# Query rows placed through DRAM, second-half scores grouped, weight splits shared with ScalarE in a two-block token mixer on eight cores

## Chip, cores and metric

One Trainium2 chip; the same program runs on its 8 cores, each on one element of the batch, and the cores do not talk to each other. The time is the device time of the slowest core in microseconds. Engines: TensorE (PE; its weight loads are PEld), VectorE (DVE), ScalarE (ACT), GpSimd (POOL), and SyncE (SP), which here only issues DMAs.

## The reference

Per core, x and ctx are 256 x 1024, all in f32. Block 0 is a linear attention over channels with a low-rank key projection and an MLP, gated; then a square linear map, gated. Block 1 is a head-wise softmax attention, gated, then an int8-style quantized gated MLP. LN is a LayerNorm over the last axis (1024).

```
y   = LN(x)                                        # channels 256, positions 1024
q   = Wq y + bq ;  k = v = (Wk ctx + bk) proj      # proj: 1024 -> 128
msg = softmax(q_h^T k_h / 4) v_h                   # 16 heads of 16 channels
h   = relu(bn(W1 [y ; Wm msg + bm] + b1))          # 512 channels
x   = x + g0 (W2 h + b2)
x   = x + g1' (LN(x) @ identity.T)                 # 1024 x 1024, a given matrix
x   = x + g0' linear_attention(LN(x), ctx, ctx)    # 8 heads of 32
x   = x + g1'' down(clip(silu(gate(q8)) * up(q8))) # weights gate, up, down: 1024 x 512
```

## The kernel before, in words

The program is written by hand for each engine; semaphores tie the engines together. TensorE follows one list, `pe_order()` (L56): each entry names a piece of work and the PSUM bank that it fills. A piece begins with `claim`, which waits until the bank's previous content has been read; another engine begins with `filled`, which waits until the bank is full. TensorE executes the list strictly in order, so one piece that cannot start holds all behind it.

Attention works in four stages z = 2h + g: h is the half of the positions (512 each), g a group of four head pairs p. For a pair, `query_parts` (L871) on VectorE splits the scaled queries in two f16 parts (`QHL`), and `select` (L404), two matmuls with 0/1 matrices, lays them out as rows of the stacked operand `QS`: high part, low part, high part again, so that one f16 matmul against the stacked keys `KE` gives an f32-like product. ScalarE or VectorE copies each select result from PSUM to `QS` (`place_queries`, L625 and L956). `maxima` (L413) computes scores with positions on the partitions; VectorE takes the row maxima (L953). `shift_parts` turns four pairs' maxima into two f16 parts, `turn` (L425) transposes them, ScalarE copies them (L640), and SP's `shifts` (L287) moves them by four small DMAs into spare rows of `QS`, where they act as the softmax shift. `score` (L434) then gives the shifted scores with keys on the partitions; ScalarE's `exps` (L651) writes them to `PT`, which holds two stages. `weigh` (L440) makes the sums and the messages; VectorE's `messages` (L970) divides (a reciprocal L973, a product L976). `layer1` is the part of W1 that takes y, `layer1_message` the part that takes the messages; x0 to x3 and m0 to m3 are their blocks for a half; `relu` (L657) reads them; `layer2` (L475) follows, and `residual` (L978) adds it.

Four weights are split into f16 high and low parts on the chip: identity, gate, up, down. For each, ScalarE's `weight_rows` (L701) takes row bounds of the raw f32 data as it lands, VectorE's `weight_bound` and TensorE's `w_sums` combine them, `weight_unit` (L1074) makes a power-of-two scale, and `weight_parts` (L1093) writes a high part (L1102) and a low part (L1104) for each lot of 1024 columns: eight lots of the identity, four of each other weight. The parts of gate, up and down (4 KB a lot and partition) are written into the buffer `BIG`, one slot ahead of the raw data, where `KE`, `QS` and `PT` lay before. So the loads of the raw data on POOL's DMA queue (L1284 to L1311) wait for those to be done with.

Before `shifts`, SP's queue holds all early loads; among them seven that are needed late: `SMALL` (four broadcast vectors and `BO`), `W1A` and `W2T` (2,368 KB). `keep_warm` entries are dummy matmuls.

From `xt` on, the token stage: `normed`, `xt`, `copy_x`, the `identity` matmuls (two parts of each operand), `exp_q` and `attend` (block 1's attention), then quantization, gate, up, down for the two tiles t = 0, 1.

## Time and profile before

| | |
|---|---|
| time, median of 3 runs | 210.88 us (210.83 to 211.16) |
| profiled execution, its own time | 211.82 us |
| its span, slowest core (core 1) | 210.0 us (all cores: 206.1 to 210.0) |
| busy: TensorE, weight loads | 186.9 us (89%), 102.9 us (49%) |
| busy: VectorE, ScalarE, POOL | 156.1 us (74%), 97.0 us (46%), 26.3 us (13%) |
| DMA queue of POOL, of SP | 11.53 MB, 8.06 MB |
| chain that ended last | PE 47%, DVE 16%, ACT 6%, issue 3% of the span |

The span runs from the first to the last instruction of a core; the execution's own time has some launch and end around it. Busy shares are means over stages with different limits. The chain is followed back from the last instruction to what released it.

### The profile page before, as it was taken

What the parts mean: (1) busy time and instruction counts of PE and PEld (TensorE: products, weight loads), DVE (VectorE), ACT (ScalarE), POOL (GpSimd) and SP (SyncE); (2) the same over time, 40 slices, a digit from 0 to 9 for tenths busy, and PEclk for the clock granted to TensorE, in tenths of its full rate; (3) what the DMA queues carried; (4) which work ended last, traced back from release to release, by engine and by line L of the source; (5) the groups of instructions that cost most, each with busy time, mean ns of one, the idle gap of its engine ahead of it and who ended that gap; (6) DMA issues with size and microseconds to landing.
All of it is one profiled execution on the core that took longest, in us unless ns stands there. A gap on an engine that the chain in (4) does not pass through costs nothing.

```text
span 210.0 us, 2886 instructions; the slowest of 8 cores (206.1 to 210.0 us)
## 1 busy us (share of the span) xinstructions
PE 186.9 (89%) x1074; PEld 102.9 (49%) x1074; DVE 156.1 (74%) x279; ACT 97.0 (46%) x139; POOL 26.3 (13%) x33
## 2 busy tenths in 40 slices
PE   8979799999898897799999989899999888868872
PEld 8866335587443233334334434454568686434330
DVE  0045789865797770799699798979978778698984
ACT  2002753753896758536226741660540655683110
POOL 3001000087010100000501001100000331600000
PEclk9999999999999999999999999999999979999999
...
GB/s 112 185 391 319 197 265 60 3 3 25 179 102 284 59 361 2 0 3 0 12 298 336 316 239 2 0 0 3 0 0 3 0 3 0 0 0 0 2 56 147
DMA packets 6703, 20.84 MB, mean 99 GB/s; under 512 B 737, under 2 KB 1058, under 8 KB 6690
## 3 DMA queue, kind: packets, MB, share of 16 engines
q0 software_dynamic: 2976, 11.53, 16.9%
q1 hardware_dynamic: 3282, 8.06, 12.5%
q10 hardware_dynamic: 432, 1.07, 1.9%
...
q14 instruction: 4, 0.03, 0.0%
...
## 4 chain that ended last, share of the span: by engine, by line
PE 47%; DVE 16%; ACT 6%; issue 3%; POOL 0%; DVEq 0%; ACTq 0%
PE bank L308 47%; DVE NMAX L953 2%; DVE BIG L1104 2%; DVE SUMS L973 2%; DVE BIG L1102 1%; ACT QHL L701 1%; ACT QT L604 1%; DVE H L1125 1%; DVE H L1129 1%; DVE AM L1131 1%; ACT EXPS L686 1%; DVE BIG L958 1%; ACT QHL L688 1%; ACT BIG L651 1%; ACT QHL L713 1%
## 5 line engine op out<-in xcount | busy, mean ns | idle before, releaser
L953 DVE TENSOR_REDUCE NMAX<-bank 128x4 f32<-128x512 f32 x32 | 20.4, 683 | 5.6 <-PE bank L308 5.5
L651 ACT ACTIVATE BIG<-bank,SCALE 128x512 f32<-128x512 f32 x32 | 20.1, 681 | 7.5 <-PE bank L308 7.4
L308 PE MATMUL bank<-EARLY,XN 128*128 128x512 f16 x96 | 21.5, 379 | 0.3 <-ACT XN L667 0.3
L308 PE MATMUL bank<-BIG 128*128 128x256 f16 (+1 forms) x96 | 19.2, 310 | 2.0 <-DVE KV L926 0.6
L973 DVE RECIPROCAL SUMS<-bank 128x512 f32<-128x512 f32 x4 | 13.4, 3356 | 4.6 <-PE bank L308 4.6
L308 PE MATMUL bank<-ONES 128*128 128x128 f32 x108 | 15.8, 314 | 1.0 <-POOL ONES L1268 1.0
L1104 DVE SCALAR_TENSOR_TENSOR BIG<-BIG,WUP 128x1024 f16<-128x1024 f32 x12 | 15.3, 1275 | 1.6 <-ACT BIG L707 1.3
L308 PE MATMUL bank<-BIG,QT 128*128 128x512 f16 x64 | 14.5, 379 | 2.2 <-ACT QT L604 2.2
L308 PEld LDWEIGHTS bank<-ONES 128*128 128x128 f32 x108 | 15.2, 227 | 1.8 <-POOL ONES L1268 1.0
L701 ACT ACTIVATE QHL<-BIG 128x2048 bf16<-128x2048 f32 x6 | 11.4, 1906 | 9.4 <-DMA BIG<-in_wg_t 9.4
L308 PE MATMUL bank<-XN,W1A 128*128 128x512 f32 x32 | 15.2, 599 | 0.0
L308 PEld LDWEIGHTS bank<-BIG 128*128 128x128 f16 x96 | 8.3, 97 | 14.0 <-issue 3.6
L308 PE MATMUL bank<-H,W2T 128*128 128x512 f32 x32 | 14.3, 594 | 1.0 <-ACT H L657 1.0
L308 PE MATMUL bank<-MSG,W1M 128*128 128x512 f32 x32 | 14.7, 592 | 0.0
L308 PEld LDWEIGHTS bank<-EARLY,XN 128*128 128x128 f16 x96 | 9.3, 99 | 10.9 <-issue 0.8
L850 DVE BATCH_NORM_STATS2 ST<-XA 128x6 f32<-128x512 f32 x4 | 2.6, 685 | 13.6 <-DMA XA<-in_x 13.6
L1262 POOL TENSOR_TENSOR TRSTD<-TVE,MHALF 128x1 f32<-128x1 f32 x6 | 3.3, 554 | 58.8 <-DVE TVE L994 58.8
L673 ACT ACTIVATE EXPS<-XA,TNMR,TRSTD 128x512 f32<-128x512 f32 x4 | 3.0, 806 | 16.6 <-DVE TNMR L998 16.6
L604 ACT ACTIVATE BIG<-bank 128x512 f16<-128x512 f32 x13 | 7.6, 596 | 6.6 <-PE bank L308 6.5
L308 PEld LDWEIGHTS bank<-BIG,QT 128*128 128x128 f16 x64 | 6.0, 97 | 9.4 <-issue 2.8
L1104 DVE SCALAR_TENSOR_TENSOR EARLY<-EARLY,WUP 128x1024 f16<-128x1024 f32 x8 | 10.3, 1284 | 0.3
L308 PEld LDWEIGHTS bank<-H,W2T 128*128 128x128 f32 x32 | 5.9, 190 | 8.7 <-issue 8.7
...
## 6 DMA issues: line engine op xcount, KB each, us to landing
...
out<-XA SPq DMA_DIRECT2D x4, 256.0 KB, 2.7
```

The costliest lines, as they stand in the source:

```text
L308: return nc.tensor.matmul(dst, l, r, start=first, stop=last, **kw)
L604: nc.scalar.activation(dst, src[:], ACT.Copy).then_inc(done, 1)
L651: nc.scalar.activation(PT[:, z % 2, p % GP, e, :], src[:], ACT.Exp, scale=SCALE[:]).then_inc(done, 1)
L673: nc.scalar.activation(EQ[t][:, h], XA[:, t, h], ACT.Exp, bias=TNMR[:, t, A_OF:A_OF + 1], scale=TRSTD[:, t, A_OF:A_OF + 1]).then_inc(eq_do ...
L686: nc.scalar.activation(XS[t][:, 0, :], XS[t][:, 0, :], ACT.Identity, bias=PMAGIC[:], scale=RSC[:, t, 0:1]).then_inc(rounded[t], 1)
L688: nc.scalar.activation(QI[t][:, 0, :], XS[t][:, 0, :], ACT.Identity, bias=NMAGIC[:]).then_inc(qi_done[t][0], 1)
L701: nc.scalar.activation(ABS[:, at % 2 * n * N:(at % 2 + 1) * n * N], RAW[w][:, lot:lot + n, :].rearrange("p a n -> p (a n)"), ACT.Abs, accu ...
L850: nc.vector.bn_stats(ST[:, c, k, :], XA[:, c, k * HALF:(k + 1) * HALF]).then_inc(stats, 1)
L953: nc.vector.tensor_reduce(NMAX[:, t:t + 2, 2 * p:2 * p + 2], src[:].rearrange("p (t e k) -> p t e k", t=2, k=LAND), AX_X, ALU.max, negate= ...
L973: nc.vector.reciprocal(SUMS[:, z % 2, :], total[:]).then_inc(done, 1)
L1104: nc.vector.scalar_tensor_tensor(part(w, lot, 1), RAW[w][:, lot, :], WUP[:, w:w + 1], part(w, lot, 0), ALU.mult, ALU.subtract).then_inc(w_ ...
L1262: nc.gpsimd.tensor_tensor(dst, src, MHALF[:, 0:n], ALU.pow).then_inc(done, 1)
```

## The change

1. **Queries.** Stage 0 keeps its four `select` pieces. Stages 1 to 3 are written to a DRAM tensor and read back by SP in three DMAs each, straight into the rows of `QS`. `QS` and `KE` get another row order: three blocks of 32 rows for a pair of heads, with the shifts in rows 96 to 99; the heads of a pair are kept apart by a scale of 0 or 1 when `KE` is written. The seven late loads go behind stage 1's placement, and all placements stand ahead of `shifts(0)`.
2. **Order.** x0 and x1 of the first half move between the `scores(0, p)`; the scores of the second half follow each other more closely; sum and message of stages 1 and 2 get banks 0 and 1; `w_sums(UP)` moves between the last two `layer2`.
3. **Weights.** Raw data lies two slots behind the parts instead of one; the gate load waits for message 2 too, the up load for message 3. All high parts of gate, up and down are written by ScalarE, with waits on earlier low parts; the low parts are moved forward on VectorE.

```diff
     def weigh(z):
-        return [(("sum", z), 5), (("message", z), 4)]
+        return [(("sum", z), (5, 0, 0, 5)[z]), (("message", z), (4, 1, 1, 4)[z])]
...
-        return [(("layer1", h, o), 6 + o % 2)], [(("layer1_message", h, o), None)]
+        return [(("layer1", h, o), (6, 7, 4, 5)[o])], [(("layer1_message", h, o), None)]
...
+    order += select(0) + select(1)
+    early = {GP: layer1(0, 0)[0], GP + 2: layer1(0, 1)[0]}
     for p in range(PAIRS):
-        order += maxima(0, p) + beside[p] + select((p + 2) // PAIRS, (p + 2) % PAIRS)
+        order += maxima(0, p) + beside[p]
+        if p + 2 < GP:
+            order += select(p + 2)
     for p in range(PAIRS):
         order += maxima(1, p)
-        if p + 2 < PAIRS:
-            order += select(1, p + 2)
         if p == 0:
             order += turn(1)
         if p == GP:
             order += turn(2)
-        order += scores(0, p)
-    order += weigh(0) + turn(3) + scores(1, 0) + weigh(1)
...
-            order += x0 + scores(1, 1) + x1 + scores(1, 2) + m0 + m1 + [(("w_sums", IDENTITY_OF), 0)] + scores(1, 3) + x2 + m2 + weigh(2)
-            order += scores(1, 4) + x3 + scores(1, 5) + m3 + scores(1, 6)
-        else:
-            order += x0 + scores(1, 7) + layer2(0, 0) + weigh(3) + x1 + layer2(1, 0) + m0 + m1 + x2 + [(("w_sums", GATE_OF), 1)] + m2 + x3 + m3
-    order += layer2(0, 1) + layer2(1, 1) + [(("w_sums", UP_OF), 7)]
+        order += scores(0, p) + early.get(p, [])
+    (x0, m0), (x1, m1), (x2, m2), (x3, m3) = [layer1(0, o) for o in range(HC)]
+    order += weigh(0)[:1] + turn(3) + weigh(0)[1:] + scores(1, 0) + weigh(1) + scores(1, 1) + x2 + scores(1, 2) + x3 + m0
+    order += [(("w_sums", IDENTITY_OF), 0)] + scores(1, 3) + m1 + scores(1, 4) + weigh(2) + scores(1, 5) + m2 + scores(1, 6) + m3 + scores(1, 7)
+    (x0, m0), (x1, m1), (x2, m2), (x3, m3) = [layer1(1, o) for o in range(HC)]
+    order += x0 + x1 + weigh(3) + layer2(0, 0) + layer2(1, 0) + x2 + x3 + m0 + [(("w_sums", GATE_OF), 2)] + m1 + m2 + m3
+    order += layer2(0, 1) + [(("w_sums", UP_OF), 3)] + layer2(1, 1)
...
-        RAW = [BIG[:, 1 + LOTS * w:1 + LOTS * (w + 1), :] for w in range(3)] + [EARLY[:, 0:NT, :]]
+        RAW = [BIG[:, 2 + LOTS * w:2 + LOTS * (w + 1), :] for w in range(3)] + [EARLY[:, 0:NT, :]]
...
+            def place_queries(z):
+
+                h, g = divmod(z, GROUPS)
+                sp.wait_ge(q_low, z + 1)
+                sp.dma_start(queries[z].rearrange("t p n -> p t n"), QHL[:, :, g, half_of(h)]).then_inc(queries_out, 16)
+                sp.wait_ge(queries_out, 16 * z)
+                if z == 1:
+                    sp.wait_ge(queries_zero, 1)
+                for s, t in enumerate((0, 1, 0)):
+                    sp.dma_start(QS[ROWS * s:ROWS * (s + 1), g * GP:(g + 1) * GP, half_of(h)],
+                                 queries[z, t].rearrange("(j r) n -> r j n", r=ROWS)).then_inc(placed[z], 16)
+
+            for z in range(1, STAGES):
+                place_queries(z)
+                if z == 1:
+                    for dst, src in SMALL[::-1]:
+                        sp.dma_start(dst, src).then_inc(wide_in, 16)
+                    sp.dma_start(W1A[:], w1a_t).then_inc(w1_in, 16)
+                    sp.dma_start(W2T[:], w2_t).then_inc(w2_in, 16)
...
-                for a in range(2):
-                    for e in range(2):
-                        k = a * HEADS // GROUPS + e
-                        sp.dma_start(QS[ROWS * e + KROWS + a:ROWS * e + KROWS + a + 1, g * GP:(g + 1) * GP, half_of(h)],
-                                     NMT[k:k + HEADS // GROUPS - 1:2, z, :]).then_inc(nm_in[z], 16)
+                for j in range(GP):
+                    sp.dma_start(QS[KROWS:KROWS + 4, g * GP + j, half_of(h)], NMT[4 * j:4 * j + 4, z, :]).then_inc(nm_in[z], 16)
...
-                if i == 0:
-                    wait_read(pe, "select", h, p)
+                z = h * GROUPS + p // GP
+                if i == 0 and z == 0:
+                    wait_read(pe, "select", p)
+                elif i == 0 and p % GP == 0:
+                    pe.wait_ge(placed[z], 48)
...
+            def weight_high(w, lot):
+
+                if lot >= 2:
+                    act.wait_ge(w_low[w], lot - 1)
+                elif w != GATE_OF:
+                    act.wait_ge(w_low[w - 1], lot + 3)
+                act.wait_ge(w_chain[w], 6)
+                nc.scalar.activation(part(w, lot, 0), RAW[w][:, lot, :], ACT.Copy, scale=WUP[:, w:w + 1]).then_inc(w_high[w], 1)
...
             weight_rows(IDENTITY_OF, 1)
+            weight_rows(IDENTITY_OF, 2)
             exps(1, 1)
-            weight_rows(IDENTITY_OF, 2)
+            weight_rows(IDENTITY_OF, 3)
             exps(1, 2)
...
                 weight_rows(GATE_OF, k)
+            weight_rows(UP_OF, 0)
             relu(1, 0)
+            weight_high(GATE_OF, 0)
             relu(1, 1)
-            weight_rows(UP_OF, 0)
+            weight_rows(UP_OF, 1)
+            weight_high(GATE_OF, 1)
             relu(1, 2)
-            weight_rows(UP_OF, 1)
+            weight_high(GATE_OF, 2)
             relu(1, 3)
+            weight_high(GATE_OF, 3)
+            weight_rows(DOWN_OF, 0)
+            weight_high(UP_OF, 0)
+            weight_rows(DOWN_OF, 1)
             normed(0)
             copy_x(0)
             normed(1)
-            weight_rows(DOWN_OF, 0)
             copy_x(1)
-            weight_rows(DOWN_OF, 1)
+            for lot in range(1, LOTS):
+                weight_high(UP_OF, lot)
+            weight_high(DOWN_OF, 0)
+            weight_high(DOWN_OF, 1)
             act.wait_ge(magic_set, 2)
             exp_q(0)
             attend(0)
-            down_high(0)
-            down_high(1)
+            weight_high(DOWN_OF, 2)
+            weight_high(DOWN_OF, 3)
...
-            weight_parts(GATE_OF)
+            weight_parts(GATE_OF, 0, 3)
             weight_bound(UP_OF)
+            weight_parts(GATE_OF, 3)
+            weight_unit(UP_OF)
+            weight_parts(UP_OF, 0, 1)
             residual(0, 1)
...
             norm_shift(0, A_OF)
-            weight_parts(UP_OF, 2)
+            weight_parts(UP_OF, 3)
+            weight_parts(DOWN_OF, 0, 1)
...
                 wait_read(pool, "score", NH - 1, PAIRS - 1, e)
+            wait_read(pool, "message", STAGES - 2)
             load_weight(GATE_OF, wg_t)
-            wait_read(pool, "message", STAGES - 2)
+            wait_read(pool, "message", STAGES - 1)
             load_weight(UP_OF, wu_t)
-            wait_read(pool, "message", STAGES - 1)
             load_weight(DOWN_OF, wd_t)
```

## Rows read from the trace of the kernel before

**Rows 1.** The chain that ended last, in order of time: start us, us, what, count

```profile
85.08 32.62 PE bank L308 x130
...
133.07 31.85 PE bank L308 x230
```

**Rows 2.** Timeline, 84 to 132 us: start us, us, engine, line, operation [idle before <-releaser]

```profile
122.88 0.78 ACT L657 ACTIVATE H<-bank,HBIAS,HSCALE 128x512 f32<-128x512 f32 x1 [0.76 <-PE bank L308]
...
123.80 7.11 PE L308 MATMUL bank<-H,W2T 128*128 128x512 f32 x16 [0.96 <-ACT H L657]
...
127.92 0.74 DVE L983 SCALAR_TENSOR_TENSOR XA<-bank,GATE,XA 128x512 f32<-128x512 f32 x1
...
131.67 1.07 PE L308 MATMUL bank<-EYE,MSG 128*128 128x128 f32 x8 [0.54 <-ACT MSG L662]
```

**Rows 3.** Timeline of TensorE, 28 to 54 us

```profile
39.95 0.59 PE L308 MATMUL bank<-QHL,H 128*128 128x512 f16 x2
...
53.62 0.39 PE L308 MATMUL bank<-BIG 128*128 128x512 f16 x1
```

**Rows 4.** Timeline of VectorE, 28 to 30 us

```profile
28.44 0.69 DVE L877 TENSOR_TENSOR QHL<-H,QHL 128x512 f16<-128x512 f32 x1
```

**Rows 5.** DMA issues: tensors, queue, count, KB each, median us to landing

```profile
out<-XA SPq DMA_DIRECT2D x4, 256.0 KB, 2.7
```

**Rows 6.** Timeline of SP's queue, from 9 and from 53 us

```profile
10.27 1.77 SPq L283 DMA_DIRECT2D SWG<-in_sw_gate  x1
...
16.00 1.43 SPq L285 DMA_DIRECT2D W2T<-in_w_t  x1
...
54.49 1.80 SPq L293 DMA_DIRECT2D BIG<-EXPS  x3
```

**Rows 7.** Windows: stretch, busy us (count) of each engine, clock, DMA share, GB/s

```profile
28.00:32.00 4.00, 3.70 (x17) 1.68 (x15) 3.44 (x8) 1.86 (x4) 0.00 (x0) 1.00 0.88 299
```

**Rows 8.** Timeline of POOL, 58 to 70 us

```profile
58.68 0.76 POOL L1303 DMA_DIRECT2D EARLY<-in_ident_t  x1 [7.64 <-ACT BIG L651]
...
69.45 0.75 POOL L1303 DMA_DIRECT2D EARLY<-in_ident_t  x1 [10.01 <-DMA BIG<-EXPS]
```

**Rows 9.** Timeline of ScalarE, 76 to 86 us

```profile
79.38 1.91 ACT L701 ACTIVATE QHL<-EARLY 128x2048 bf16<-128x2048 f32 x1 [1.00 <-DMA EARLY<-in_ident_t]
```

**Rows 10.** Timeline of VectorE, 84 to 112 us

```profile
86.80 0.74 DVE L1102 TENSOR_SCALAR EARLY<-EARLY,WUP 128x1024 f16<-128x1024 f32 x1
...
87.58 1.28 DVE L1104 SCALAR_TENSOR_TENSOR EARLY<-EARLY,WUP 128x1024 f16<-128x1024 f32 x1
...
95.11 3.35 DVE L973 RECIPROCAL SUMS<-bank 128x512 f32<-128x512 f32 x1
...
99.17 0.75 DVE L1102 TENSOR_SCALAR EARLY<-EARLY,WUP 128x1024 f16<-128x1024 f32 x1
```

**Rows 11.** Timeline, 100 to 110 us

```profile
101.61 1.50 POOL L1289 DMA_DIRECT2D BIG<-in_wg_t  x2 [31.40 <-ACT BIG L651]
...
108.85 1.91 ACT L701 ACTIVATE QHL<-BIG 128x2048 bf16<-128x2048 f32 x1 [7.80 <-DMA BIG<-in_wg_t]
```

**Rows 12.** Timeline, 145 to 155 us

```profile
148.61 1.52 ACT L673 ACTIVATE EXPS<-XA,TNMR,TRSTD 128x512 f32<-128x512 f32 x2 [8.47 <-DVE TNMR L998]
...
149.71 1.88 PE L308 MATMUL bank<-EXPS,KV 128*128 128x512 f32 x4
...
152.64 1.15 ACT L707 ACTIVATE BIG<-BIG,WUP 128x1024 f16<-128x1024 f32 x1 [0.42 <-DVE BIG L1104]
```

**Rows 13.** Windows about the fall of TensorE's clock

```profile
165.00:170.00 5.00, 3.92 (x32) 2.93 (x36) 2.71 (x5) 3.85 (x6) 3.62 (x2) 1.00 0.00 0
...
170.00:173.50 3.50, 3.50 (x65) 3.12 (x55) 3.33 (x8) 2.39 (x2) 0.11 (x1) 0.52 0.02 5
```

**Rows 14.** Timeline of TensorE, 145 to 173 us

```profile
156.67 1.95 PE L308 MATMUL bank<-EYE,RW 128*32 128x128 f32 x64
...
169.72 3.29 PE L308 MATMUL bank<-EYE,RW 128*32 128x128 f32 x64 [0.54 <-DVE RW L1046]
```

More of the change, by code:

```diff
@@ L121, in batch_program @@
                   sw_gate, sw_up, sw_down, inv_gate, inv_up, inv_inter, out):
+    queries = nc.dram_tensor("queries", (STAGES, 2, P, HALF), F16, kind="Internal").ap()
     with ExitStack() as ctx:
@@ L623, in norm_apply @@
                 nc.scalar.activation(XN[:, c, half_of(h)], XA[:, c, half_of(h)], ACT.Identity, bias=NMR[:, c:c + 1], scale=RSTD[:, c:c + 1]).then_inc(xn_done, 1)
-            def place_queries(h, p):
-                copy(QS[:, p, half_of(h)], "select", h, p)
             def exp_c(t):
@@ L741, in _ @@
             place_keys(0)
-            place_queries(0, 0)
-            place_queries(0, 1)
+            for p in range(2):
+                copy(QS[:, p, half_of(0)], "select", p)
             for p in range(PAIRS):
@@ L752, in _ @@
                     copy_e(p - 5)
-                place_queries((p + 2) // PAIRS, (p + 2) % PAIRS)
+                if p + 2 < GP:
+                    copy(QS[:, p + 2, half_of(0)], "select", p + 2)
                 if 2 <= p < 4:
@@ L756, in _ @@
             for p in range(PAIRS):
-                if p + 2 < PAIRS and p % 2 == 0:
-                    place_queries(1, p + 2)
                 if p == 0:
@@ L763, in _ @@
                 exps(0, p)
+            shift(3)
             weight_rows(IDENTITY_OF, 0)
             exps(1, 0)
-            shift(3)
             weight_rows(IDENTITY_OF, 1)
+            weight_rows(IDENTITY_OF, 2)
             exps(1, 1)
-            weight_rows(IDENTITY_OF, 2)
+            weight_rows(IDENTITY_OF, 3)
             exps(1, 2)
-            weight_rows(IDENTITY_OF, 3)
             relu(0, 0)
+            exps(1, 3)
             relu(0, 1)
-            exps(1, 3)
-            relu(0, 2)
             exps(1, 4)
             exps(1, 5)
+            relu(0, 2)
+            exps(1, 6)
             relu(0, 3)
-            exps(1, 6)
             exps(1, 7)
@@ L1176, in _ @@
                 maxima(1, p)
-                if p % 2:
-                    place_queries(1, p + 2)
                 if p == 0:
@@ L1183, in _ @@
                 maxima(1, p)
-                if p % 2 and p + 2 < PAIRS:
-                    place_queries(1, p + 2)
             shift_parts(3)
@@ L1349 @@
                     at = np.arange(DH)
-                    selects[(2 * j + e) * DH + at, form, t, j, ROWS * e + s * DH + at] = 1
+                    selects[(2 * j + e) * DH + at, form, t, j, ROWS * s + DH * e + at] = 1
     shared = {
```

103 lines of the change are left out of this document (41 added, 62 removed).

## The prediction

> **What bounds the kernel now.** I read the views in this order. The table of busy shares says that TensorE works 89% of the span, VectorE 74%, ScalarE 46%. The chain in order of time then says where that matters: from 85 us on it stays on TensorE for tens of microseconds [rows 1] (32.6 us in one piece from the mark's matmul on), broken by short handovers to VectorE and ScalarE, the last of them the first LayerNorm of the token stage between 127.9 and 131.7. From 133.07 to 164.9 it is TensorE alone. So what moves the end is (a) TensorE work taken out of 29 to 164, and (b) any new moment at which TensorE has nothing it may start. An engine that gets less work while TensorE stays busy gives nothing. The timeline of TensorE, ScalarE, VectorE and the SP queue gives the order in which they meet.
>
> Two instants serve as marks. M is the end of w_sums(IDENTITY), 85.46 before (0.39 us of matmul from 85.08 [rows 1]). T is the end of layer2(0, 1), half of the sixteen matmuls that start at 123.80: 127.35 before [rows 2].
>
> **Part 1, queries through DRAM.** Twelve of sixteen select pairs go. A pair shows 0.59 us on TensorE [rows 3]; seven of them stood before score(0, 0), so TensorE would like to begin it 4.1 us sooner than 53.62 at best, at 49.5. ScalarE's and VectorE's copies go too; they were covered. place_keys writes whole tiles with a scale in as many instructions, and POOL clears query rows instead of keys while it waits for the first statistics anyway: nothing, at worst 0.1. In return SP does three placements. Stage 1 can start at 29.13, when VectorE has the low part [rows 4]. The store is 256 KB, as the final stores are, 2.7 us from issue to landing [rows 5]: 31.8. Its three reads take 0.6 us of SP each, by the shift DMAs [rows 6]: 33.6. They land by 36, before maxima(0, 4) wants them, which stands directly behind the select at 39.95: covered. Then SP issues seven loads that stood before: from 10.27 to 17.43, 7.2 us [rows 6], to 40.8; their 2.42 MB at 299 GB/s [rows 7] need 8.1 us, to 41.7. The stage 2 store is queued behind them: 44.4. Reads: 46.2. Stage 3 store: 48.9, reads: 50.7. Only now comes shifts(0), formerly free to go as soon as turn(0) had been copied, ahead of all this: four DMAs of 0.6 us, and a landing 2.4 us after the last starts (the stage 1 ones began at 54.49, three in 1.8, and let POOL go on at 58.68 [rows 6, 8]): score(0, 0) may start at 54.9. What is queued behind it on TensorE is the whole order; ScalarE's exps and VectorE's maxima(1, 1) wait for TensorE. So the selects' gain turns into 5.4 us of idle TensorE and a start 1.3 us later than before.
>
> The Trainium skill (DMA: Bandwidth & Descriptors, Anatomy of one DMA) puts a fixed cost of about 2 us on each DMA, most of it the completion. The 4 KB shift DMA's 2.4 us agrees, and by that page alone the six serial steps would come out the same to within 1 us.
>
> **Part 2, the grouped scores.** Two layer1 blocks (four passes each, 1.8 us by 7.11 for sixteen [rows 2]) now fill gaps between scores(0, p), and sum and message of stage 1 have banks of their own, so TensorE no longer waits there for the reciprocal. But ScalarE now takes weight_rows(IDENTITY, 2) ahead of exps(1, 1), and that needs the second identity load. It is issued when the stage 2 shifts land; before, at 69.45, when the first load's data was out, and it was used at 79.38, 9.9 us on [rows 8, 9]. The first load goes out when shifts(1) land: 57.3 by the SP sum, 1.4 earlier than 58.68. So the second is usable at 78.1. Then 2.1 us of weight_rows (1.91 and the accumulator read), exps(1, 1) frees both score banks by 81.5, and TensorE, idle since x2, runs scores(1, 2), x3, m0, w_sums: 4.5 us from 80.9. M = 85.5: the same instant, with 11 layer1 blocks still to do instead of 12.
>
> **Part 3, weights.** The DMA of the up weights now waits for messages(3), since raw data sits two slots further back. From M VectorE needs 1.3 us for the unit, seven split pairs of 2.1 and two messages of 4.1 [rows 10]: 24.2 us, so 109.7 and the issue at 109.8. Usable 7.2 us after issue, as the gate load was (101.61 to 108.85) [rows 11]: 117.0. ScalarE has weight_rows(UP, 0) before relu(1, 0), and then two weight_rows (2.1), four relus (0.78) and three weight_high (1.15) up to relu(1, 3): 10.8 us, 127.8 [rows 2, 12]. TensorE would be ready at M plus 38.3 (before, M to 123.80), less one block 1.8 and the 0.96 of idle time: 121.1. It idles 6.7 us. T = 127.8 + 3.6 = 131.4, against 127.35: **plus 4.0**. I take the gate load's time because the situation is the same, an idle DMA queue; the lower bound is 5, half of what the identity load of twice the size took, the upper 10, that whole time [rows 8, 9].
>
> After T, residual(0, 1) stood 0.56 us behind it (127.92). Now weight_unit(UP) and the first low part of UP stand ahead of it on VectorE, and w_sums(UP) is placed behind layer2(0, 1). So 0.4 for w_sums, 1.3 for the unit, 1.15 for ScalarE's high part, 1.28 for the low part: 4.1 us. All of stats, root, normed and xt(0) hang on residual(0, 1): **plus 3.5**. Cover: layer2(1, 1), 3.6 us, which formerly covered nearly all of the norm (xt waited 0.54 us only) [rows 2].
>
> exp_q(0) started at 148.61, directly after its norm_shift, and attend(0) followed at 149.71 with TensorE busy up to it [rows 12]. ScalarE now first does weight_high(DOWN, 1), which waits for the fourth low part of UP, and VectorE does that after the same norm_shift: 1.28 + 1.15 = 2.4 us later, of which some 0.2 was slack: **plus 2.2**. TensorE cannot pass attend(0), so identity(1, 1) and what follows to 164.9 move with it.
>
> The high parts taken off VectorE (eight of 0.74) come where VectorE is not what TensorE waits for: nothing. The moved parts of DOWN near 185 in the gate and up stage likewise: VectorE waits for TensorE's gate(1) behind them.
>
> **Clock.** TensorE was busy 3.9 of the 5 us from 165 to 170, with two short waits, and then its granted clock was 0.52 on average to 173.5, that is mostly the 1.2 GHz level [rows 13]; a weight() block took 3.29 us instead of 1.95 [rows 14], 1.3 us more. Three idle stretches of 4 to 7 us are new. I count one such fall on the path: **plus 1.3** (bounds 0, and three times that).
>
> **Sum.** 4.0 + 3.5 + 2.2 + 1.3 = 11.0 on the profiled execution's 211.82 us: 222.8. That execution lies 0.94 above the median of 210.88, so on the median's scale the forecast is 221.9 us.
>
> **Rivals.**
> 1. As summed, 221.9 us. Chance 0.50.
> 2. The SP queue runs faster than I think: its seven loads cost 0.6 us each to issue, like the shift DMAs, 4.2 instead of 7.2, and the data keeps pace. score(0, 0), both identity loads and M come 3 us sooner, the rest stays: 218.9. For: the small issues of [rows 6]. Against: its first and last load took 1.77 and 1.43, and 2.42 MB at the rate of [rows 7] end no earlier than 41.7. Chance 0.17.
> 3. The DRAM path is slower: each of the three stores and reads takes 1 to 2 us more with eight cores at it, and M comes 4 us later: 225.9. For: the second shift DMA took until 69.45 beside a large load [rows 8]. Against: on SP's queue nothing large is left after 42. Chance 0.10.
> 4. The clock falls after each of the three idle stretches: 2.6 us more than counted, 224.5. For: it fell after far shorter waits [rows 13]. Against: behind score(0, 0) VectorE and ScalarE set the pace, so a slow TensorE costs little. Chance 0.08. The Trainium skill (TensorE: Matmul & The Clock Gate, Part 1) states that the array clock is halved after idleness and returns with sustained work, which would make this the rule; the lower level is seen in [rows 13].
> 5. Faster: placements and identity load are never late. This decides only if M falls below 75.8, since T is M + 45.8 and must undercut 127.35 - 3.5 - 2.2. For that the second identity half must be usable by 68.4 rather than 78.1, and the loads behind place_queries(1) must not hold it. At M = 74 the time is 209.0. For it speaks only that nothing else is queued on SP once the early loads are in. Chance 0.12.
> 6. The gains and waits cancel within 0.2%. Chance 0.03.
>
> **How the numbers follow.** Low end of the costs: M 3 us sooner, up load 2.2 faster, no clock fall: 215.4. High end: M 3.5 later, load 2.8 slower, 2.6 more of clock: 230.8; all at once is unlikely. The range 214.5 to 228.0 leaves out rivals 5 and 6 and about 0.05 above. A difference of 0.2% is what a measurement of this kernel can tell from no change. Faster 0.12, same 0.03, slower 0.85.
>
> **What would show it.** Right: score(0, 0) near 55 with TensorE idle before it, waiting for the DMA that writes the shift rows; weight_rows waiting for the identity load while scores(1, 2) is held; TensorE idle 5 to 7 us before layer2(0, 1), released by ScalarE's relu, and that by the up load; xt(0) 7.8 us after T instead of 4.3; exp_q(0) 2.4 us behind its norm_shift. Wrong: score(0, 0) before 51, a second identity load usable before 70, or relu(1, 3) ending before TensorE is through with m3.

## The result, and the profile after

The changed kernel takes 236.07 us (median of 4, 235.69 to 236.52), the kernel before beside it 211.02 us: ratio 1.117, 95% interval 1.112 to 1.123. The forecast was 221.9 us, range 214.5 to 228.0: the right direction, and under half of the loss. A later run of both gave 1.104 (1.093 to 1.116). The profiled execution took 236.52 us, its slowest core (1) 234.5 us of span; the other cores 225.6 to 232.3.

The page of the profile (busy us and share; tenths of 40 slices; the chain's shares):

```profile
span 234.5 us, 2819 instructions; the slowest of 8 cores (225.6 to 234.5 us)
PE 191.0 (81%) x1050; PEld 103.7 (44%) x1050; DVE 148.3 (63%) x268; ACT 101.3 (43%) x138; POOL 28.9 (12%) x33
PEclk9999999996569998899999967859999997999999
...
PE 33%; DMA 24%; DVE 20%; ACT 9%; SPq 7%; issue 6%; POOL 0%; DVEq 0%; ACTq 0%
```

TensorE is busy for 4 us more than before (191.0 against 186.9), in a span 24.5 us longer: most of the loss is waiting. Before, the chain was TensorE for 47%; now a quarter of it is DMA. The chain in order of time names the transfers, first among them the stores of the queries:

```profile
28.30 2.17 DMA queries<-QHL
...
38.94 11.41 DMA queries<-QHL
...
52.19 7.57 DMA queries<-QHL
...
78.63 9.77 DMA EARLY<-in_ident_t
...
121.65 6.96 DMA BIG<-in_wu_t
```

SP's queue, 28 to 62 us (start, us of issue); L285 is a store, L290 its reads, L297 to L299 the seven late loads:

```profile
28.30 0.38 SPq L285 DMA_DIRECT2D queries<-QHL  x1
30.49 1.28 SPq L290 DMA_DIRECT2D BIG<-queries  x3
31.81 0.43 SPq L297 DMA_DIRECT2D BO<-in_blocks  x1
...
33.70 2.75 SPq L297 DMA_DIRECT2D SWG<-in_sw_gate  x1
36.50 1.89 SPq L298 DMA_DIRECT2D W1A<-in_w1a_t  x1
...
38.94 1.18 SPq L285 DMA_DIRECT2D queries<-QHL  x1
50.37 1.78 SPq L290 DMA_DIRECT2D BIG<-queries  x3
52.19 0.71 SPq L285 DMA_DIRECT2D queries<-QHL  x1
59.77 1.25 SPq L290 DMA_DIRECT2D BIG<-queries  x3
```

The same 256 KB are in DRAM 2.2 us after issue the first time, 11.4 the second and 7.6 the third. The second stands behind the seven loads; beside the third run two broadcast loads of POOL:

```profile
48.53 0.79 POOL L1302 DMA_DIRECT2D IGU<-in_inv_gate  x1
49.31 0.56 POOL L1303 DMA_DIRECT2D IGU<-in_inv_up  x1
67.84 0.76 POOL L1314 DMA_DIRECT2D EARLY<-in_ident_t  x1 [17.97 <-DMA BIG<-EXPS]
```

In windows (last three columns: clock, DMA share, GB/s) the DMA engines are busy nearly all the time and carry little:

```profile
34.00:38.00 4.00, 3.23 (x12) 1.12 (x11) 4.00 (x9) 2.04 (x4) 0.00 (x0) 1.00 0.90 76
38.00:42.00 4.00, 4.00 (x31) 3.01 (x30) 2.80 (x10) 1.88 (x4) 0.15 (x1) 1.00 1.00 136
```

TensorE waits for this, and then for the three weight handovers:

```profile
59.49 1.01 PE L319 MATMUL bank<-BIG 128*128 128x256 f16 x4 [9.05 <-DMA BIG<-queries]
...
64.91 1.44 PE L319 MATMUL bank<-BIG 128*128 128x512 f16 x4 [3.88 <-DMA BIG<-EXPS]
...
91.87 3.05 PE L319 MATMUL bank<-XN,W1A 128*128 128x512 f32 x4
...
97.00 0.38 PE L319 MATMUL bank<-WDIAG,ONES 128*128 128x128 f32 x2
...
138.47 6.24 PE L319 MATMUL bank<-H,W2T 128*128 128x512 f32 x8 [5.51 <-ACT H L665]
144.54 0.38 PE L319 MATMUL bank<-WDIAG,ONES 128*128 128x128 f32 x2
...
152.26 1.94 PE L319 MATMUL bank<-EYE,MSG 128*128 128x128 f32 x8 [3.90 <-ACT MSG L670]
```

layer2(0, 1) takes 6.24 us where half of the sixteen of [rows 2] took 3.6. Its window shows a granted clock of 0.57, mostly the 1.2 GHz level:

```profile
138.50:144.50 6.00, 6.00 (x8) 2.51 (x9) 2.11 (x4) 2.76 (x3) 0.00 (x0) 0.57 0.00 0
```

score(0, 0) starts at 64.91 (53.62 before, [rows 3]), M is 97.4 (85.5), T 144.6 (127.4), xt(0) at 152.26 (131.67, [rows 2]). On ScalarE the up load holds the relus, and exp_q(0) stands behind weight_high(DOWN, 1):

```profile
128.63 1.91 ACT L709 ACTIVATE QHL<-BIG 128x2048 bf16<-128x2048 f32 x1 [6.59 <-DMA BIG<-in_wu_t]
...
172.12 1.15 ACT L718 ACTIVATE BIG<-BIG,WUP 128x1024 f16<-128x1024 f32 x1 [0.90 <-DVE BIG L1115]
173.18 1.51 ACT L681 ACTIVATE EXPS<-XA,TNMR,TRSTD 128x512 f32<-128x512 f32 x2
```

A ledger by the prediction's marks, read from TensorE's timeline of each core, in means over the eight cores and good to 0.2 us. "M to relu" runs to the start of layer2(0, 1), which waits for the last relu; the last column is the whole span:

| kernel | score(0,0) | M | M to relu | M to T | T to xt(0) | xt(0) to attend(0) | attend(0) to end | span |
|---|---|---|---|---|---|---|---|---|
| before | 52.6 | 83.7 | 38.4 | 41.9 | 4.3 | 18.0 | 60.5 | 208.5 |
| after | 63.5 | 93.5 | 40.8 | 46.4 | 7.7 | 21.4 | 60.4 | 229.5 |
| a_again | 62.1 | 92.4 | 40.8 | 46.4 | 7.7 | 21.5 | 60.4 | 228.3 |

The loss of 21.0 us is 9.8 ahead of M, 4.5 + 3.4 + 3.4 behind it. The slowest core loses 24.5, since M lies between 90.4 and 97.4 over the cores and core 1 has the latest. Lengths are compared by this ledger below. Ratios and times leave out executions that ran some per cent longer at a lower granted clock; the ratios of e1 to e4 are not set beside the others, since the kernel before ran there some 12 us longer than elsewhere, at a granted clock of 0.90 on nearly all cores, and the profiled executions of e2 (cores 0 to 3), e11, e12_best and e15 were themselves of the longer kind, the last three by 1.5 to 2.1%.

### The profile page after: what moved, and what is told of

Its sections match the earlier page's. It is cut to its first block, busy times and chain, and to the rows that moved or that the text cites. A ratio compares the mean times of both kernels' runs of the same rounds, so it can differ in the third digit from the quotient of the medians.

```text
span 234.5 us, 2819 instructions; the slowest of 8 cores (225.6 to 234.5 us)
## 1 busy us (share of the span) xinstructions
PE 191.0 (81%) x1050; PEld 103.7 (44%) x1050; DVE 148.3 (63%) x268; ACT 101.3 (43%) x138; POOL 28.9 (12%) x33
## 4 chain that ended last, share of the span: by engine, by line
PE 33%; DMA 24%; DVE 20%; ACT 9%; SPq 7%; issue 6%; POOL 0%; DVEq 0%; ACTq 0%
PE bank L319 33%; DMA queries<-QHL 9%; DMA EARLY<-in_ctx_t 5%; DMA EARLY<-in_ident_t 4%; DVE EARLY L1115 4%; DMA BIG<-in_wu_t 3%; DVE SUMS L986 3%; DMA BIG<-EXPS 3%; DVE EARLY L1113 2%; SPq L297 2%; SPq L290 2%; ACT BIG L718 2%; SPq L305 2%; ACT BIG L659 1%; ACT QHL L709 1%
## 5 line engine op out<-in xcount | busy, mean ns | idle before, releaser
L319 PE MATMUL bank<-BIG 128*128 128x256 f16 (+1 forms) x96 | 20.8, 339 | 16.8 <-DMA BIG<-queries 9.1
L319 PE MATMUL bank<-EARLY,XN 128*128 128x512 f16 x96 | 23.1, 398 | 0.0
L319 PE MATMUL bank<-H,W2T 128*128 128x512 f32 x32 | 17.0, 685 | 5.5 <-ACT H L665 5.5
L718 ACT ACTIVATE BIG<-BIG,WUP 128x1024 f16<-128x1024 f32 x12 | 13.7, 1147 | 13.3 <-DVE WUP L1099 10.5
L1115 DVE SCALAR_TENSOR_TENSOR BIG<-BIG,WUP 128x1024 f16<-128x1024 f32 x12 | 15.1, 1271 | 6.7 <-ACT BIG L718 6.7
L709 ACT ACTIVATE QHL<-BIG 128x2048 bf16<-128x2048 f32 x6 | 11.4, 1906 | 14.7 <-DMA BIG<-in_wg_t 8.1
L319 PE MATMUL bank<-ONES 128*128 128x128 f32 x108 | 16.4, 322 | 1.0 <-POOL ONES L1277 1.0
L319 PEld LDWEIGHTS bank<-ONES 128*128 128x128 f32 x108 | 15.8, 235 | 1.8 <-POOL ONES L1277 1.0
L319 PE MATMUL bank<-XN,W1A 128*128 128x512 f32 x32 | 15.9, 631 | 0.0
L319 PE MATMUL bank<-MSG,W1M 128*128 128x512 f32 x32 | 15.3, 611 | 0.0
L319 PEld LDWEIGHTS bank<-H,W2T 128*128 128x128 f32 x32 | 6.8, 220 | 15.0 <-issue 15.0
L319 PEld LDWEIGHTS bank<-MSG,W1M 128*128 128x128 f32 x32 | 6.4, 204 | 7.0 <-issue 6.6
## 6 DMA issues: line engine op xcount, KB each, us to landing
EARLY<-in_ctx_t SPq DMA_DIRECT2D x2, 512.0 KB, 10.8
```

Of the source, the lines that this page charges most:

```text
L319: return nc.tensor.matmul(dst, l, r, start=first, stop=last, **kw)
L709: nc.scalar.activation(ABS[:, at % 2 * n * N:(at % 2 + 1) * n * N], RAW[w][:, lot:lot + n, :].rearrange("p a n -> p (a n)"), ACT.Abs, accu ...
L718: nc.scalar.activation(part(w, lot, 0), RAW[w][:, lot, :], ACT.Copy, scale=WUP[:, w:w + 1]).then_inc(w_high[w], 1)
L1115: nc.vector.scalar_tensor_tensor(part(w, lot, 1), RAW[w][:, lot, :], WUP[:, w:w + 1], part(w, lot, 0), ALU.mult, ALU.subtract).then_inc(w_ ...
```

## The experiments

Theory A: the second and third stores are slow by what shares the DMA engines with them, and this sets M; the handovers add three terms; a fall of TensorE's granted clock behind the idle time adds to each. Rivals: a trip through DRAM is slow by itself (B), or M hangs on ScalarE's order and the identity load (C).

**The queue.** e1_igu_late moves the two broadcast loads:

```diff
-            pool.dma_start(IGU[:, 0, :], wide(inv_gate, N)).then_inc(igu_in, 16)
-            pool.dma_start(IGU[:, 1, :], wide(inv_up, N)).then_inc(igu_in, 16)
...
             load_weight(DOWN_OF, wd_t)
+            pool.dma_start(IGU[:, 0, :], wide(inv_gate, N)).then_inc(igu_in, 16)
+            pool.dma_start(IGU[:, 1, :], wide(inv_up, N)).then_inc(igu_in, 16)
```

> The changed kernel, with POOL's two broadcast loads of 1/gate and 1/up (now issued at 48.5 and 49.3 us, 52.19 being the start of the third store) moved behind the load of the down weights. Theory A (queue mates): the third store and its reads took 7.6 us because these two loads moved beside them; alone it takes 2.2 as the first store did. SP's stage 3 reads start near 55 instead of 59.77, score(0, 0) at 60 to 61 instead of 64.91, the second half of identity and M (97.35) 4 us sooner, the whole 3 to 5 us shorter: 231 to 233. Theory B (the trip through DRAM is slow by itself): the third store still needs 6 us or more, score(0, 0) stays at 64 or later, time within 1 us of 236. Theory C (M hangs on the order of ScalarE and the identity load alone): score(0, 0) is sooner, M is not.

e2_loads_first moves the seven loads, e3_both does both:

```diff
             sp.dma_start(CX, rows(ctx_in)).then_inc(cx_in, 16)
+            for dst, src in SMALL:
+                sp.dma_start(dst, src).then_inc(wide_in, 16)
+            sp.dma_start(W1A[:], w1a_t).then_inc(w1_in, 16)
+            sp.dma_start(W2T[:], w2_t).then_inc(w2_in, 16)
...
-                if z == 1:
-                    for dst, src in SMALL[::-1]:
-                        sp.dma_start(dst, src).then_inc(wide_in, 16)
-                    sp.dma_start(W1A[:], w1a_t).then_inc(w1_in, 16)
-                    sp.dma_start(W2T[:], w2_t).then_inc(w2_in, 16)
```

> The changed kernel, with SP's seven late loads (four broadcast vectors, BO, W1A, W2T) put back ahead of all three query placements, as the kernel before had them. Theory A: the second store took 11.4 us because it stood behind 2.4 MB on the same DMA engines, and SP spent 7 us issuing them; with them gone the store takes 2 to 3 us, all three placements are over by 45, shifts(0) goes when turn(0) is copied (near 48), score(0, 0) starts at 50 to 53 instead of 64.91, M near 85 to 88 instead of 97.35, time 224 to 227. Theory B: each store still takes 6 us or more and score(0, 0) is no sooner than 60, time 232 or more. Theory C: score(0, 0) sooner, M unchanged and time 235 or more.

> Both moves together: seven loads ahead of the placements, and the broadcast loads of 1/gate and 1/up behind the down weights. Theory A: with the seven loads away the third store is over before 48.5, so the second move adds nothing much: 224 to 227, within 1 us of the run with the seven loads moved alone. What remains over the kernel before (13 to 15 us) is in the weights' handovers and the clock. Theory B: no less than 231. Theory C: M stays at 95 or later.

Two more kernels split the seven loads, both with the IGU loads late. In e13 only the loop over SMALL stands ahead of the placements, in e14 only W1A and W2T:

> The changed kernel with the 1/gate and 1/up loads late, and of the seven loads only the four broadcast vectors and BO (1,344 KB written, of which 1,280 from one row each) ahead of the placements; W1A and W2T (1,024 KB, ordinary) stay between the first and the second store. If broadcast loads are what holds the second store (they moved at about 100 GB/s): 1,024 KB at 300 GB/s is 3.4 us, so the second store takes 4 to 6 us instead of 11.4. If the sum of bytes decides: 1,024 of 2,368 KB leave 11.4 x 0.43 = 5 us too, so the sister run tells them apart.

> As its sister, but W1A and W2T ahead and the four broadcast vectors and BO (1,344 KB) between the first and the second store. If broadcast loads are slow in themselves: 1,344 KB at 100 GB/s need 13 us from their issue at 31.8, the second store lands at 45 or later and takes 8 us or more from its issue. If only bytes count: 1,344 KB at 300 GB/s need 4.5 us, the store takes 3 to 6 us.

| kernel | stores 1, 2, 3: issue to reads, us, over the cores | score(0,0) | M | span | time, lowest to highest |
|---|---|---|---|---|---|
| after | 2.1-2.2, 11.4-14.6, 4.9-7.6 | 63.5 | 93.5 | 229.5 | 235.7 to 236.5 |
| e1 | 2.2, 9.9-14.7, 2.6-3.5 | 57.9 | 89.4 | 225.2 | 229.4, 231.9 |
| e2 (cores 4 to 7) | 4.5-6.7, 2.7-4.7, 2.4-3.1 | 50.7 | 82.9 | 219.0 | 225.8, 225.9 |
| e3 | 3.1-9.0, 2.5-4.0, 2.5-4.4 | 50.5 | 82.5 | 219.0 | 225.3 to 227.7 |
| e13 | 2.1-3.3, 5.7-7.5, 2.5-4.2 | 50.6 | 82.4 | 218.3 | 224.3, one run |
| e14 | 2.1-2.6, 6.7-10.9, 2.7-4.2 | 53.6 | 84.7 | 220.6 | 228.3, one run |

SP's queue of e3 on core 1, then of e14 on core 3:

```profile
34.22 0.71 SPq L289 DMA_DIRECT2D queries<-QHL  x1
37.06 1.25 SPq L294 DMA_DIRECT2D BIG<-queries  x3
...
44.08 1.94 SPq L304 DMA_DIRECT2D BIG<-EXPS  x3
```

```profile
33.81 3.03 SPq L299 DMA_DIRECT2D SWG<-in_sw_gate  x1
36.89 1.86 SPq L287 DMA_DIRECT2D queries<-QHL  x1
47.04 1.27 SPq L292 DMA_DIRECT2D BIG<-queries  x3
```

Theory A holds and B falls: with nothing large in front a store lands in 2.4 to 4.7 us. C falls as the cause of the loss: M follows score(0, 0), in means it is 9.8 us later where score(0, 0) is 10.9 later (after against before), and 11.0 sooner where that is 13.0 sooner (e3 against after). ScalarE's order still has a smaller share in M, as e12 shows below. The third store's mates cost 4 us (e1); with the seven loads ahead that move gives nothing more (e2, e3 both 219.0). The changed kernel run again (a_again) bears this out with no edit: on cores 3 and 5 the third store went out at 46.9 and 48.1, before POOL's two loads (48.5 and 48.7), and took 2.5 and 2.7 us, and 4.7 to 7.0 on the others. Its second store took 9.3 to 16.0, a wider spread than expected.

e13 and e14 answer the side question with neither theory pure: from the issue of the first of the loads to the landing of the store behind them, 1.31 MB with the two ordinary loads took 7.8 us in the mean (6.7 to 8.5), 1.64 MB with the wide ones 12.0 (9.7 to 15.1), all 2.68 MB in the changed kernel 18.6. That is 168, 137 and 144 GB/s, issue and landing included. The lot with the broadcast loads is a fifth slower, but even the ordinary one comes nowhere near the 299 of [rows 7]. Why was not tried.

**The weights' part undone.** e4 takes RAW's place, POOL's waits and the sequences of ScalarE and VectorE from the kernel before:

```diff
-        RAW = [BIG[:, 2 + LOTS * w:2 + LOTS * (w + 1), :] for w in range(3)] + [EARLY[:, 0:NT, :]]
+        RAW = [BIG[:, 1 + LOTS * w:1 + LOTS * (w + 1), :] for w in range(3)] + [EARLY[:, 0:NT, :]]
...
-            wait_read(pool, "message", STAGES - 2)
             load_weight(GATE_OF, wg_t)
-            wait_read(pool, "message", STAGES - 1)
+            wait_read(pool, "message", STAGES - 2)
             load_weight(UP_OF, wu_t)
+            wait_read(pool, "message", STAGES - 1)
```

> The changed kernel with its third part undone: raw data one slot behind the parts, loads of gate and up waiting for what they waited for before, high parts of gate and up on VectorE, weight_rows, weight_high and splits in the order of before on ScalarE and VectorE. Queries through DRAM and TensorE's order stay (w_sums(UP) between the last two layer2 too). Summed from the trace of the changed kernel: 2.7 us of structure before layer2(0, 1), 3.4 before xt(0), 1.6 before attend(0), and of 6.5 us of clock at least the 4.8 behind these idle stretches: 223.5 to 228. If the handovers were hidden by the late M (a rival: VectorE's and ScalarE's splits are late whatever their order, since M is late), the gain is under 4 us: 232 or more. M itself should stay within 2 us of 97.4; if it falls by more, ScalarE's order (weight_rows(IDENTITY, 2) ahead of exps(1, 1)) cost something too.

Measured: M 91.6, M to T 42.4, T to xt(0) 4.0, xt(0) to attend(0) 18.1, span 215.7, 13.8 less than after; time 222.3 to 225.5 us. The three segments are back near their lengths of before, so the rival of a hidden handover falls. The clock is not quite back: TensorE still waits 2.65 us ahead of layer2(0, 1) on every core, and on cores 1, 2 and 7 layer2(0, 1) then takes 5.37 us, on the others 3.67.

**Each handover by itself**, on the changed kernel. e5_relu_first, e6_residual_first (also, weight_high(UP, 0) goes behind copy_x(1)) and e7_exp_first:

```diff
-            weight_rows(UP_OF, 0)
             relu(1, 0)
...
             relu(1, 3)
+            weight_rows(UP_OF, 0)
+            weight_rows(UP_OF, 1)
```

```diff
-            weight_unit(UP_OF)
-            weight_parts(UP_OF, 0, 1)
             residual(0, 1)
...
             normed(1)
+            weight_unit(UP_OF)
             weight_bound(DOWN_OF)
             copy_x(1)
-            weight_parts(UP_OF, 1, 2)
+            weight_parts(UP_OF, 0, 2)
```

```diff
-            weight_high(DOWN_OF, 0)
-            weight_high(DOWN_OF, 1)
             act.wait_ge(magic_set, 2)
             exp_q(0)
+            weight_high(DOWN_OF, 0)
+            weight_high(DOWN_OF, 1)
             attend(0)
```

> The changed kernel, with both weight_rows(UP) behind relu(1, 3) on ScalarE, nothing else. The prediction's step: layer2(0, 1) waits for the up load by way of relu. Then M to the start of layer2(0, 1) falls from 40.0 to 41.2 to about 38.2, and without the idle stretch the clock holds, so M to the end of layer2(0, 1) is 41.7 rather than 44.6 to 47.7. But w_sums(UP) and the unit, which stand ahead of residual(0, 1), still need the rows of UP: I expect 2 to 4 us of it to come back between there and xt(0), 7.7 us now, and a total gain of 1 to 4. Rival (the idle time comes from VectorE's late splits and not from the load): layer2(0, 1) starts no sooner.

> The changed kernel, with residual(0, 1) ahead of the unit and first low part of UP on VectorE, and the first high part of UP on ScalarE behind copy_x(1). The prediction's step: the end of layer2(0, 1) to xt(0) falls from 7.7 to 4.2 us. The low parts of UP come later by one, so up to 1 us may return at attend(0). Total 2.5 to 5 us shorter than 236 (5 if the clock, which falls in the 4 us of idle time, now holds). Rival (normed(0) waits for ScalarE's weight_rows(DOWN) and weight_high(UP, 0) rather than for the residual): 6 us or more remain.

> The changed kernel, with exp_q(0) ahead of weight_high(DOWN, 0) and (DOWN, 1) on ScalarE. The prediction's step: xt(0) to attend(0) falls from 21.0 to 22.0 us to 19.4 to 20.4; what remains over the 18.1 of the kernel before is the clock (identity matmuls at half of it after the idle stretch ahead of xt(0)). Total 1.6 us shorter. Rival (attend(0) waits for something else, for example the identity results on VectorE): no change.

| kernel | M to relu | M to T | T to xt(0) | xt(0) to attend(0) | span | time |
|---|---|---|---|---|---|---|
| after | 40.8 | 46.4 | 7.7 | 21.4 | 229.5 | 235.7 to 236.5 |
| e5 | 36.9 | 40.6 | 9.5 | 21.4 | 221.8 | 226.4 |
| e6 | 40.8 | 46.3 | 4.0 | 19.8 | 223.8 | 232.1 |
| e7 | 40.8 | 46.8 | 7.7 | 20.0 | 225.2 | 230.6 |

Each of the three rests on one execution, and spans and times also carry a score(0, 0) between 60.2 and 62.9, where after has 63.5; the segments don't. e5 gives 5.8 us up to T, of which 1.8 come back between T and xt(0), just under the 2 to 4 expected: w_sums(UP) now waits 0.62 us, and residual(0, 1) stands behind it. layer2(0, 1) starts earlier than expected (M plus 36.9, not 38.2). e6 gives 3.7 as expected, and 1.6 more on xt(0) to attend(0), a stretch into which it moves a high part and takes nothing out: with no idle time ahead of xt(0) the clock stays up. The core 1 rows of after and the core 4 rows of e6 show it in one block of 16 matmuls, 5.16 us against 3.61:

```profile
154.13 5.16 PE L319 MATMUL bank<-EARLY,XN 128*128 128x512 f16 x16
```

```profile
138.50 1.36 PE L319 MATMUL bank<-EYE,MSG 128*128 128x128 f32 x8
139.90 3.61 PE L319 MATMUL bank<-EARLY,XN 128*128 128x512 f16 x16
```

**The clock alone.** e8_warm puts dummy matmuls, which compute nothing that is used, in two idle stretches:

```diff
-    order += layer2(0, 1) + [(("w_sums", UP_OF), 3)] + layer2(1, 1)
+    order += [(("warm", 20), None)] + layer2(0, 1) + [(("w_sums", UP_OF), 3)] + layer2(1, 1) + [(("warm_up", 14), None)]
...
+            def warm_up(n):
+                wait_read(pe, "w_sums", UP_OF)
+                warm(n)
```

> The changed kernel, with TensorE kept busy in two of its idle stretches: 20 dummy matmuls of 128x128 in f32 between m3 and layer2(0, 1), and 14 between layer2(1, 1) and xt(0); nothing else moved. They take 2.2 and 1.5 us at full clock and lie inside waits of 4.9 to 6.7 and 3.9 us, so in themselves they cost nothing. If the clock falls because TensorE stands still there, and this costs what the traces seemed to show: layer2(0, 1) takes 3.6 instead of 5.2 to 6.2 us, M to T 43 to 45 instead of 44.6 to 47.7, xt(0) to attend(0) 19.6 to 20.4 instead of 21.0 to 22.0, in all 3 to 5 us less than the changed kernel beside it. Rival (the fall answers to the load over a longer stretch, or the dummies only fill part of it): under 1 us.

> The changed kernel unaltered, as the measure for the run beside it and for the first four, where the kernel before ran at 220 us of span and a granted clock of 0.90: 1.10 to 1.12 of the kernel before, spans of 225 to 235, the second store 11 to 15 us from issue to landing on every core, the third 5 to 8.

```profile
136.51 3.67 PE L319 MATMUL bank<-H,W2T 128*128 128x512 f32 x8 [1.75 <-ACT H L669]
...
147.73 1.06 PE L319 MATMUL bank<-EYE,MSG 128*128 128x128 f32 x8 [0.77 <-ACT MSG L674]
149.13 3.61 PE L319 MATMUL bank<-EARLY,XN 128*128 128x512 f16 x16 [0.34 <-ACT XN L679]
```

layer2(0, 1) takes 3.67 us instead of 6.24, though it starts as late (M plus 40.8). M to T falls from 46.4 to 44.3, xt(0) to attend(0) from 21.5 to 19.8: the clock in these two places is worth 3.8 us, with no wait moved. The 3 to 5 us that were expected are met. By time the ratio is 1.095 (1.081 to 1.108) beside 1.104 (1.093 to 1.116): the intervals overlap, and the segments carry this verdict. The Trainium skill (TensorE: Matmul & The Clock Gate, Part 1) has the array's clock halved after idleness and back with sustained work; by that rule the fall after every long idle stretch, of which the prediction made its fourth rival, is the ordinary case. The trace agrees: with the idle stretches filled, 6.24 us became 3.67.

**Putting it together.** e11 is e3 and e4 in one:

> Queries through DRAM and TensorE's new order kept; seven loads ahead of the placements, the 1/gate and 1/up loads late, and the weights' part undone. From the two runs that did each half alone: score(0, 0) near 50, M 79 to 86 (core 1 near 80), M to the end of layer2(0, 1) 41.7, from there to xt(0) 4.0, xt(0) to attend(0) 18.1, rest 59.5 to 60.4: spans of 203 to 210 us, clock 0.97 or more. Theory A with additive parts: about 4 us shorter than the kernel before where that runs at its spans of 206 to 210. Rival (the parts are not additive, since a sooner M makes the early splits or the gate load the limit): M to layer2 grows to 44 or more and spans come out at 210 to 214.

1.010 (1.001 to 1.020), spans 204.0 to 215.6, mean 209.4: not the 4 us less than before that were expected. T to xt(0) (3.8) and xt(0) to attend(0) (18.1) are as expected. M to T is 43.2 in the mean, not 41.7: behind the wait of 2.65 us that e4 has too, layer2(0, 1) takes 5.37 us on six cores. And M is 84.1 although score(0, 0) is at 51.9: on five cores TensorE stood still for 1.7 to 3.5 us ahead of scores(1, 2), whose bank exps(1, 1) frees behind weight_rows(IDENTITY, 2) (0.8 to 1.4 on the other three), and on the four that waited 3.0 us or more x3 then took 3.15 to 3.62 us instead of 1.88. On core 7:

```profile
83.90 1.19 PE L318 MATMUL bank<-BIG 128*128 128x512 f16 x2 [3.52 <-ACT BIG L658]
84.88 3.62 PE L318 MATMUL bank<-XN,W1A 128*128 128x512 f32 x4
```

So e12_best takes out that wait and two more (weight_bound(UP) also goes behind residual(0, 1)):

```diff
-            weight_rows(IDENTITY_OF, 2)
             exps(1, 1)
-            weight_rows(IDENTITY_OF, 3)
+            weight_rows(IDENTITY_OF, 2)
             exps(1, 2)
+            weight_rows(IDENTITY_OF, 3)
...
-            relu(1, 0)
-            relu(1, 1)
-            weight_rows(UP_OF, 0)
-            relu(1, 2)
-            weight_rows(UP_OF, 1)
-            relu(1, 3)
+            for o in range(HC):
+                relu(1, o)
+            for k in range(2):
+                weight_rows(UP_OF, k)
...
-    order += layer2(0, 1) + [(("w_sums", UP_OF), 3)] + layer2(1, 1)
+    order += layer2(0, 1) + layer2(1, 1) + [(("w_sums", UP_OF), 7)]
```

> Queries through DRAM, TensorE's order, weights as before; seven loads first, 1/gate and 1/up late; and further: exps(1, 1) ahead of weight_rows(IDENTITY, 2), all four relu(1, o) ahead of weight_rows(UP), w_sums(UP) behind layer2(1, 1), and weight_bound(UP) behind residual(0, 1). In the run without these further moves TensorE idled 1 to 5 us ahead of scores(1, 2) for exps(1, 1) behind the identity load, after 3 to 5 us the clock fell (x3 3.15 to 3.6 instead of 1.88), and 2.65 us ahead of layer2(0, 1). Theory A (these idle stretches are what keeps the queue fix from paying): no idle time over 1 us before scores(1, 2), M to T 40.5, all cores at a clock of 0.98, spans of 202 to 208, time 2 to 4 us under the kernel before. Rival (M hangs on the second identity half whatever stands ahead of it, and the idle time only moves to w_sums(IDENTITY)): spans of 206 to 212, no faster than before.

e10_act_high has the same mends with the third part kept:

> The changed kernel with its third part kept (raw data two slots behind, high parts on ScalarE) and all mends: seven loads first, 1/gate and 1/up late, exps(1, 1) ahead of weight_rows(IDENTITY, 2), relu(1, o) ahead of weight_rows(UP), residual(0, 1) ahead of unit and low part of UP, w_sums(UP) behind layer2(1, 1), exp_q(0) ahead of weight_high(DOWN, 0). If the loss lay in the order of the work and not in the third part as such, segments come out at M 80 to 85, M to T 40.5 to 41.5, T to xt(0) 4, xt(0) to attend(0) 18 to 19: spans of 202 to 209, within 1 us of the version with the weights as before. Rival (high parts on ScalarE and the later up load cost in themselves): 3 us or more above it.

In e12 the idle time moved in part to w_sums(IDENTITY), as its rival said (1.1 to 3.5 us over the cores), though the kernel is faster than before all the same; e15 fills it:

```diff
-    order += [(("w_sums", IDENTITY_OF), 0)] + scores(1, 3) + m1 + scores(1, 4) + weigh(2) + scores(1, 5) + m2 + scores(1, 6) + m3 + scores(1, 7)
+    order += scores(1, 3) + m1 + [(("w_sums", IDENTITY_OF), 0)] + scores(1, 4) + weigh(2) + scores(1, 5) + m2 + scores(1, 6) + m3 + scores(1, 7)
```

> The best version so far, with w_sums(IDENTITY) one place later in TensorE's order, behind scores(1, 3) and m1 instead of ahead of them. There, on cores where the second identity half comes late, TensorE stood still for 2.6 us ahead of w_sums and m1 then took 3.58 us instead of 1.88 at the lower clock level. Theory A (the order puts ready work behind a wait): the 2.5 us of scores(1, 3) and m1 fill the idle time, m1 stays at 1.88, the cores that were slow come out 2 to 4 us shorter, the fast ones (idle there under 1 us) the same; time 1 to 3 us less than the run beside it. Rival (the splits of identity on VectorE are due 2.5 us later and push xt or the identity matmuls): no gain, or a loss of up to 2.5 us.

> The best version so far, unaltered, as the measure for the run beside it: 0.98 to 0.99 of the kernel before.

| kernel | ratio to before | M | M to xt(0) | score(0,0) to xt(0) | xt(0) to attend(0) | span |
|---|---|---|---|---|---|---|
| before | 1 | 83.7 | 46.3 | 77.4 | 18.0 | 208.5 |
| e11 | 1.010 (1.001 to 1.020) | 84.1 | 47.0 | 79.1 | 18.1 | 209.4 |
| e12_best | 0.987 (0.982 to 0.992) | 81.2 | 45.1 | 75.7 | 18.0 | 204.3 |
| e12_again | 0.985 (0.981 to 0.989) | 80.9 | 44.9 | 75.4 | 18.0 | 203.4 |
| e10 | 0.999 (0.995 to 1.003) | 81.3 | 47.1 | 77.7 | 18.8 | 206.6 |
| e15 | 0.981 (0.978 to 0.984) | 82.7 | 43.3 | 74.4 | 18.0 | 204.4 |

TensorE about w_sums(IDENTITY), e12_again on core 2, then e15 on core 0:

```profile
81.98 0.77 PE L318 MATMUL bank<-WDIAG,ONES 128*128 128x128 f32 x2 [3.19 <-DVE WDIAG L1072]
...
83.39 3.62 PE L318 MATMUL bank<-MSG,W1M 128*128 128x512 f32 x4
```

```profile
83.30 1.88 PE L318 MATMUL bank<-MSG,W1M 128*128 128x512 f32 x4
85.56 0.46 PE L318 MATMUL bank<-WDIAG,ONES 128*128 128x128 f32 x2 [0.39 <-DVE WDIAG L1072]
```

e12 and e15 beat both kernels, by less than 2% against the kernel before. In e15 the mark M itself stands later in TensorE's order, so its M and its M to xt(0) don't compare; score(0, 0) to xt(0) does. It is 73.7 to 78.8 over the cores of e12_again and 73.8 to 75.4 in e15: the cores that waited gain, the others stay, as its theory said. Its gain in time over e12_again, 0.4%, has overlapping intervals, and its profile had score(0, 0) 1.3 us later.

e10 misses its expectation: even mended, high parts on ScalarE cost 1.2% of time against e12, with intervals apart, and 2.3 us of span (3.1 against e12_again); the 3 us of its rival are about reached. The trace says where. T to xt(0) is 6.0 us, where e12 has 3.8. On every core VectorE waits 4.2 us for ScalarE's last high part of GATE, which the mended order leaves behind both rows of UP; the low part and then residual(0, 1) stand behind it, on core 1 2.2 us after T (125.2), where in e12 residual(0, 1) starts at T:

```profile
126.27 1.28 DVE L1113 SCALAR_TENSOR_TENSOR BIG<-BIG,WUP 128x1024 f16<-128x1024 f32 x1 [4.20 <-ACT BIG L717]
127.47 0.74 DVE L994 SCALAR_TENSOR_TENSOR XA<-bank,GATE,XA 128x512 f32<-128x512 f32 x1
```

So this loss, too, may be one of order and not of the third part as such; an order with that high part ahead of the rows of UP was not run.

## Why the prediction was right or wrong

**Part 1, queries through DRAM: the term that was mis-sized.** This is the step that failed: what a store costs while other transfers are under way. M was to stay at 85.5; on core 1 it is 97.4. The prediction had store 2 landing at 44.4 by "their 2.42 MB at 299 GB/s"; it landed at 50.37, since the 2.68 MB from the first of the loads to the store went at 144 GB/s. That is 6.0 us. Store 3 was to take 2.7 us, "on SP's queue nothing large is left after 42"; it took 7.6, with POOL's two broadcast loads beside it, which the prediction left out though they had their place in the unchanged code: 4.9. Less 0.9 gained at the last reads and the shifts this makes score(0, 0) 10.0 later than 54.9, and another 1.75 of clock on x3 and m0 makes M. The order in which things wait was as forecast: store, reads, shifts(0), score(0, 0), identity halves. The third rival had the direction at a third of the size, and its reason against was the false one. The cost of the store was taken from the four at the very end, with no load beside them [rows 5], and the rate from a window that moved other tensors [rows 7]. The view of [rows 5] also lists the late loads themselves, in the unchanged kernel, with 15 to 18 us from issue to landing:

```profile
W1A<-in_w1a_t SPq DMA_DIRECT2D x1, 512.0 KB, 18.2
```

The Trainium skill (DMA: Bandwidth & Descriptors, Queues, rings and completion order) has each DMA engine take a queue's descriptors in ring order and go round between queues; by that the second store starts only behind what is ahead of it on its own queue, and the third shares the engines with POOL's loads. The trace agrees: 11.4 and 7.6 us, where the first took 2.2.

**Part 2, the grouped scores.** Right that TensorE waits before scores(1, 2) for exps(1, 1) behind the identity load. It waits 1.8 us on core 1. From e11 to e12, with this wait taken out (the other moves of e12 lie behind M), M falls from 84.1 to 81.2.

**Part 3, weights.** The three steps were right in place and nearly in size, in means and without the clock: relu 2.4 late (forecast 4.0), T to xt(0) 3.4 (3.5), exp_q(0) 1.8 by e8 and 1.4 by e7 (2.2). The first is smaller because ScalarE needed 9.7 us from the start of weight_rows(UP, 0) to the end of relu(1, 3), not the 10.8 summed; the up load itself was usable at M plus 31.2 (31.5 forecast).

**Clock.** Forecast 1.3, one fall. Measured 3.8 in two places (e8), on core 1 1.75 more ahead of M. It was the fourth rival's mechanism, and its price, 2.6 on top of the 1.3, is what e8 shows.

**Sum.** In means: 9.8 at M, 7.6 for the handovers (9.7 forecast), 3.7 of clock: 21.1, against 21.0 of span.
